# A table of places, in half ticks, for the side stages of a software-pipelined macaron block

### Which function is being tuned?

```python
x = x + 0.5 * ffn(layernorm(x), ...)
x = x + attn(layernorm(x), ...)
x = x + 0.5 * ffn(layernorm(x), ...)
# ffn: 3-tap conv -> 16-head softmax attention over 512 positions -> + residual, layernorm (c)
#      -> gate softmax over 8 experts, every expert relu(x w1 + b1) w2 + b2, summed by gate
#      -> + residual, layernorm (e)
# attn: dilated; q*k summed per head, softmax over 16 positions of a segment, * v, output product
```

### What does the change do?

The place of every stage other than scores, exponentials, PV and experts is looked up in one table; the walk goes in half ticks. 40 places move. The centre step of each layer norm and the last addition of a unit get places of their own. The operations are the same.

```diff
+AT = {
+    "f_load": -46, "f_stats": -47.5, "f_centre": -45, "f_rs": -43, "f_norm": -40, "f_xT": -35, "f_xh": -35,
+    "f_xl": -35, "f_conv": -28, "f_ch": -28, "f_cl": -28, "f_q": -26, "f_q1": -26, "f_q2": -26, "f_k": -23,
+    "f_k1": -23, "f_k2": -23, "f_qs": -24, "f_ks": -21.5, "f_v": -7, "f_vs": -7, "ctx0": 56, "ctx0T": 59.5,
+    "ctx0n": 60.5, "ctx1": 88.5, "ctx1T": 90.5, "ctx1n": 90.5, "cT": 94.5, "cTs": 94.5, "x1": 97.5, "x1p": 98,
+    "c_stats": 100, "c_centre": 101, "c_rs": 100, "c_norm": 103.5, "xnT": 109, "x1f": 109.5, "x1h": 109,
+    "x1l": 110.5, "gate": 111.5, "lg": 111.5, "eg": 112.5, "pr": 113.5, "prT": 118, "prTs": 116.5,
+    "gate_out": 119, "gate_in": 120, "e_load": 180, "e_T": 183, "e_t": 183, "e_stats": 184, "e_centre": 184,
+    "e_rs": 185, "e_zb": 183, "e_norm": 186, "e_zg": 187, "e_x": 187, "e_store": 190.5, "m_load": 0,
+    "m_stats": 2, "m_centre": 3, "m_rs": 3, "m_norm": 4.5, "m_xT": 9, "m_xh": 9, "m_xl": 10, "m_q": 11,
+    "m_mq": 11, "m_k": 14, "m_qk": 14, "m_s": 15, "m_sc": 15, "m_load2": 20, "m_ex": 21.5, "m_sum": 22,
+    "m_w": 23, "m_v": 24, "m_o": 24, "m_out": 32.5, "m_t": 32.5, "m_x": 33.5, "m_store": 32.5, "nm_split": -5,
+}
...
-            for t in range(TICKS):
-                if first and in_iteration(i0, 1):
-                    first(t + TICKS, Unit(i - 1, (parity - 1) % 2), t, i, i0)
-                if mid_tick and in_iteration(i0, "mid"):
-                    mid_tick(t, Unit(i - MID_FIRST, parity), i, i0)
+            for t in (h / 2 if h % 2 else h // 2 for h in range(2 * TICKS)):
+                for back in (0, -1):
+                    if mid_tick and in_iteration(i0, ("mid", back)):
+                        mid_tick(t + TICKS * back, Unit(i - back - MID_FIRST, parity), t, i, i0)
                 for back in (2, 1, 0, -1):
                     if in_iteration(i0, back):
                         unit_tick(t + TICKS * back, Unit(i - back, (parity - back) % 2), t, i, i0)
...
-                if T == 21 - TICKS:
+                if T == AT["f_stats"]:
                     wait(dve, s["f_in"], u.count(16, 16))
                     moments("f", u.n, lambda c: chunk(f_xn, c))
+                if T == AT["f_centre"]:
                     centre("f", u.n, f_xn)
...
-                if T - 58 in (0, 32):
-                    g = (T - 58) // 32
+                if T in CTX_EVICT:
+                    g = CTX_EVICT[T]
                     wait(act, s["a_pv"], u.count(16, 8 * g + 8))
...
-                if T + 2 in NM_AT:
-                    g = NM_AT[T + 2]
+                if T - AT["nm_split"] in NM_AT:
+                    g = NM_AT[T - AT["nm_split"]]
...
-                if T == 186:
+                if T == AT["e_zb"]:
 
                     wait(pool, s["e_in"], u.count(16, 16))
...
-            def first(T, u, t, i, i0):
-
-                if T == 110:
-                    wait_misc(pe, t, i, i0)
-                    wait(pe, s["c_xn"], u.count(1, 1))
...
+                if T == AT["xnT"]:
+                    wait_misc(pe, t, i, i0)
+                    wait(pe, s["c_xn"], u.count(1, 1))
```

More of the change, by code:

```diff
@@ L216, in macaron, with misc_use @@
         LAST_UNIT = UNITS - 1
-        misc_uses = sorted(
[L218 to L225, removed]
+        NM_AT = {19 + 16 * g: g for g in range(G)}
+        CTX_EVICT = {AT["ctx0"]: 0, AT["ctx1"]: 1}
+        CTX_TURN = {AT["ctx0T"]: 0, AT["ctx1T"]: 1}
+        CTX_NORM = {AT["ctx0n"]: 0, AT["ctx1n"]: 1}
+        def misc_use(op, free, per, k, mid=False):
+            at, back = AT[op] % TICKS, int(AT[op] // TICKS)
+            return at, ("mid", back) if mid else back, free, per, k
+        misc_uses = sorted(
+            [(at % TICKS, at // TICKS, "a_mr", 4, g + 1) for at, g in NM_AT.items()]
+            + [misc_use("ctx0T", "a_norm", 2, 1), misc_use("ctx1T", "a_norm", 2, 2), misc_use("cT", "c_cTs", 1, 1),
+               misc_use("x1", "c_x1p", 1, 1), misc_use("xnT", "c_x1h", 1, 1), misc_use("gate", "c_lg", 1, 1),
+               misc_use("prT", "c_prTs", 1, 1), misc_use("e_T", "e_t", 1, 1), misc_use("f_xT", "f_xl", 1, 1),
+               misc_use("f_conv", "f_cl", 1, 1), misc_use("f_q", "f_p2", 2, 1), misc_use("f_k", "f_p2", 2, 2),
+               misc_use("f_v", "f_vs", 1, 1)]
+            + [misc_use(op, free, 1, 1, mid=True) for op, free in
+               (("m_xT", "m_xl"), ("m_q", "m_mq"), ("m_k", "m_qk"), ("m_s", "m_sc"), ("m_v", "m_o"), ("m_out", "m_t"))],
             key=lambda use: use[0])
@@ L229, in in_iteration @@
         def in_iteration(i0, back):
-            if back == "mid":
-                return MID_FIRST <= i0 < MID_FIRST + B
+            if isinstance(back, tuple):
+                return MID_FIRST <= i0 - back[1] < MID_FIRST + B
             return 0 <= i0 - back <= LAST_UNIT
@@ L239, in wait_misc @@
                 if in_iteration(i0 - ago, b):
-                    u = i - ago - (MID_FIRST if b == "mid" else b)
+                    u = i - ago - (MID_FIRST + b[1] if isinstance(b, tuple) else b)
                     wait(pe, s[n], per * u + k)
@@ L247, in run, with walk @@
                 iteration(i, i % 2, i)
-        def walk(i, parity, i0, unit_tick, mid_tick=None, first=None):
-            for t in range(TICKS):
-                if first and in_iteration(i0, 1):
-                    first(t + TICKS, Unit(i - 1, (parity - 1) % 2), t, i, i0)
-                if mid_tick and in_iteration(i0, "mid"):
-                    mid_tick(t, Unit(i - MID_FIRST, parity), i, i0)
+        def walk(i, parity, i0, unit_tick, mid_tick=None):
+            for t in (h / 2 if h % 2 else h // 2 for h in range(2 * TICKS)):
+                for back in (0, -1):
+                    if mid_tick and in_iteration(i0, ("mid", back)):
+                        mid_tick(t + TICKS * back, Unit(i - back - MID_FIRST, parity), t, i, i0)
                 for back in (2, 1, 0, -1):
@@ L308, in wait_lo, with scale_out @@
                 wait(eng, s["h_lo"], u.count(32, k))
-        def end_block(eng, u):
+        def scale_out(eng, u):
             wait(eng, s["e_zn"], u.count(1, 1))
@@ L315, in end_block, with add_out @@
                 .then_inc(s["e_zg"], 1)
+        def add_out(eng, u):
             wait(eng, s["e_zg"], u.count(1, 1))
@@ L320, in macaron @@
         SPLIT_EVERY = TICKS // (2 * E)
-        NM_AT = {19 + 16 * g: g for g in range(G)}
-        CTX_AT = {60 + 32 * g: g for g in range(G // 2)}
         LOADS_AT = {-19: (0, 0, 0), -16: (1, 0, 0), -7: (0, 1, 0), -6: (1, 1, 0),
@@ L372, in tick @@
             def tick(T, u, t, i, i0):
-                for k, at in ((0, 40 - TICKS), (1, 43 - TICKS)):
+                for k, at in ((0, AT["f_qs"]), (1, AT["f_ks"])):
                     if T == at:
@@ L399, in tick @@
                         .then_inc(s["a_m_in"], 16)
-                if T == 119:
+                if T == AT["gate_out"]:
                     wait_sp(s["c_prTs"], u.count(1, 1))
@@ L414, in tick @@
                             .then_inc(s["gate_in"][e % GATE_RING], 16)
-                if T == 18 - TICKS and i0 >= 0:
+                if T == AT["f_load"] and i0 >= 0:
                     wait_sp(s["f_xT"], u.count(1, 0))
@@ L429, in tick @@
                     sp.dma_start(chunks(resid), src).then_inc(s["e_in"], 16)
-                if T == 191:
+                if T == AT["e_store"]:
                     wait_sp(s["e_x"], u.count(1, 1))
@@ L436, in ended_mids, with mid @@
                 return i - MID_FIRST + 1 if i0 < MID_FIRST + B else B
-            def mid(t, b, i, i0):
-                if t == 0:
+            def mid(T, b, t, i, i0):
+                if T == AT["m_load"]:
                     wait_sp(s["fills_in"], 32)
@@ L443, in mid @@
                     sp.dma_start(chunks(m_xn), rows_of(out, b.n % B)).then_inc(s["m_in"], 16)
-                if t == 20:
+                if T == AT["m_load2"]:
                     wait_sp(s["e_stored"], (i - 2) * 16)
                     sp.dma_start(chunks(resid), rows_of(out, b.n % B)).then_inc(s["m_in2"], 16)
-                if t == 33:
+                if T == AT["m_store"]:
                     wait_sp(s["m_x"], b.count(1, 1))
@@ L512, in tick @@
                     load_expert(t // SPLIT_EVERY + GATE_RING)
-                if T == 22 - TICKS:
+                if T == AT["f_rs"]:
                     inv_std("f", u.n)
@@ L525, in tick @@
                         .then_inc(s["a_n2"], 1)
-                if T == 100:
+                if T == AT["c_rs"]:
                     inv_std("c", u.n)
@@ L551, in tick, with mid @@
                                        ALU.add).then_inc(s["e_zb"], 1)
[L552 to L556, removed]
+                if T == AT["e_zg"] and i0 <= LAST_UNIT + 1:
+                    scale_out(pool, u)
+                if T == AT["e_x"] and i0 <= LAST_UNIT + 1:
+                    add_out(pool, u)
+            def mid(T, b, t, i, i0):
+                if T == AT["m_rs"]:
                     inv_std("m", b.n)
```

(132 more changed lines are left out.)

12 lines of the change are left out of this document (6 added, 6 removed).

### What did one profiled run look like?

How to read it: one execution, slowest core, us unless ns; L and a number is a source line. 1 busy time by engine, 2 the same in 40 slices (tenths; PEclk the granted TensorE clock), 3 DMA queues, 4 the chain that set the end, 5 groups by cost and what they waited for, 6 DMA issues and landing times. The chain is left out here.

```text
span 1698.9 us, 26990 instructions
## 1 busy us (share of the span) xinstructions
PE 1565.9 (92%) x8690; PEld 875.8 (52%) x8690; DVE 1181.0 (70%) x1885; ACT 1152.8 (68%) x1684; POOL 982.7 (58%) x925
## 2 busy tenths in 40 slices
PE   4888999999999999999999999999999999999986
PEld 2324555555555455554555545555554555554565
DVE  4766666767767777777677776777777767657475
ACT  2556767777777667676676766767666677776865
POOL 3412657666665657566575755757557566667233
PEclk7679999999999999999999999999999999999998
DMA  7523323241514323252241512425133231511010
GB/s 190 143 65 95 76 68 90 76 95 39 138 45 106 82 77 89 51 135 60 74 102 33 144 51 74 102 53 130 45 102 80 75 96 39 137 39 45 27 44 25
DMA packets 85853, 137.52 MB, mean 81 GB/s; under 512 B 8977, under 2 KB 49602, under 8 KB 81090
## 3 DMA queue, kind: packets, MB, share of 16 engines
q1 hardware_dynamic: 84434, 131.60, 30.2%
q0 software_dynamic: 1280, 4.20, 1.0%
HBM read 102.73 MB, written 32.77 MB: 80 GB/s over the span
## 5 line engine op out<-in xcount | busy, mean ns | idle before, releaser
L535 POOL TENSOR_TENSOR hidl<-hid,hidh 128x512 fp32r<-128x512 f32 x456 | 584.9, 1296 | 507.5 <-DVE hidh L780 321.9
L818 DVE TENSOR_REDUCE negmax<-score 128x2 f32<-128x1024 f32 x484 | 591.0, 1221 | 260.4 <-PE score L1003 257.4
L647 ACT ACTIVATE probs<-score 128x1024 f32<-128x1024 f32 x468 | 480.5, 1027 | 132.7 <-PE score L1023 130.7
L676 ACT ACTIVATE hid<-hid_y,cols 128x512 f32<-128x512 f32 x484 | 332.0, 686 | 180.7 <-PE hid_y L969 141.1
L1140 PE MATMUL ctx_ps<-probs,V 128*18 128x512 f32 x2048 | 276.8, 613 | 0.0
L1003 PE MATMUL score<-Kp,Qp 24*128 24x512 f32 x968 | 245.1, 501 | 29.4 <-DVE negmax L818 16.8
L1023 PE MATMUL score<-Qp,Kp 32*128 32x512 f32 (+1 forms) x1024 | 269.0, 506 | 3.4 <-ACT probs L640 3.3
L965 PE MATMUL hid_y<-x1h,w1h 128*128 128x512 f32 x484 | 232.5, 480 | 17.2 <-ACT hid L676 14.9
L673 ACT ACTIVATE hidh<-hid_y,cols 128x512 fp32r<-128x512 f32 x256 | 175.5, 686 | 76.7 <-PE hid_y L969 72.8
L543 POOL TENSOR_TENSOR yacc<-yacc,gated 128x512 f32<-128x512 f32 x128 | 176.3, 1377 | 65.5 <-DVE gated L796 65.5
L965 PE MATMUL hid_y<-hidh,w2h 128*128 128x512 f32 x512 | 206.5, 403 | 6.1 <-DVE gated L796 6.1
(11 more groups left out here) (184 smaller groups left out, 1905.8 us busy)
## 6 DMA issues: line engine op xcount, KB each, us to landing
gate_b<-gate_dram SPq DMA_DIRECT2D x128, 256.0 KB, 3.8
q_parts_dram<-q_parts SPq DMA_DIRECT2D x48, 256.0 KB, 3.0
k_parts_dram<-k_parts SPq DMA_DIRECT2D x48, 256.0 KB, 3.0
Qp<-q_parts_dram SPq DMA_DIRECT2D x64, 192.0 KB
Kp<-k_parts_dram SPq DMA_DIRECT2D x64, 192.0 KB
Qp<-q_parts_dram SPq DMA_DIRECT2D x32, 240.0 KB
Kp<-k_parts_dram SPq DMA_DIRECT2D x32, 240.0 KB
Qp<-q_parts_dram SPq DMA_DIRECT2D x32, 144.0 KB
```

Of the source, the lines that this page charges most:

```text
L535: pool.tensor_tensor(hidl[:, n % RING, :], hid[:, n % 2, :], hidh[:, n % RING, :].bitcast(F32), ALU.subtract).then_inc(s["h_lo"], 1)
L647: act.activation(probs[:, n % 2, 2 * j:2 * j + 2, :], score2[:], ACT.Exp, scale=SCALE)\
L676: act.activation(hid[:, n % 2, :], hid_bank(u, n), ACT.Relu, bias=col(n))\
L818: dve.tensor_reduce(negmax[:, g % 2, :, k % 8], banks_for_max(u.count(32, k))[:], AX.X, ALU.max, negate=True).then_inc(s["a_max"], 1)
```

### How fast was the old version?

| | before |
|---|---|
| median of 3 runs (lowest to highest) | 1699.45 us (1698.41 to 1703.68) |
| profiled execution, its time / span | 1700.64 us / 1698.9 us |
| TensorE busy | 1565.9 us (92%) |
| VectorE busy | 1181.0 us (70%) |
| ScalarE busy | 1152.8 us (68%) |
| GpSimd busy | 982.7 us (58%) |

### What did the forecast say?

TensorE was taken to bound the kernel, so only its waits could give time: 32 us saved, less new waits of 4 and 3 us, net 25 us, so 1674.5 us, in a range of 1656 to 1697 us.

### Faster or slower?

| | before | after |
|---|---|---|
| median | 1699.6 us | 1626.03 us |
| profiled span | 1698.9 us | 1624.4 us |
| TensorE busy | 1565.9 us (92%) | 1557.1 us (96%) |
| TensorE idle, span less busy | 133.0 us | 67.3 us |
| VectorE / ScalarE / GpSimd busy | 70 / 68 / 58% | 73 / 71 / 60% |

A forecast was written before the change was run, and what follows sets the result against it.

The forecast's parts named there:

- TensorE bounds this kernel; only its waits can give time.: Between 150 and 1600 us TensorE is nearly always busy; no work is removed, so only its waits can give time.
- x1l, 12.5 us: about 11 us go: Entry to the experts: x1n's transpose moves ahead of tick 45's PV product, hiding its evictions; about 11 of 12.5 us go.
- m_rows: all 8 us go: Mid stage: its score product moves from tick 20, right behind the row-maximum transposes, to 15; all of ScalarE's 8.2 us wait goes.
- f_xn: about 5 of 7.6 us go: Front stage: statistics start 4.5 ticks earlier, transpose 3 later; about 5 us go, the rest may return when VectorE awaits the load.
- hid, 14.9 us: about 5 us go: Wait for ScalarE behind GpSimd's closing block: the 1.74 us addition of b2 goes 3 ticks ahead; about 5 us go.
- negmax, 14.9 us: about 3 us go: Wait for VectorE's row maxima of the scores: shorter groups of statistics on VectorE save about 3 us.
- New waits: 7 us: x1 product close behind the mid's output, 4 us over 8 mids; first context eviction ahead of an exponential, 3 us over 16 units.
- The strongest way to slower: Both context evictions hold ScalarE and the exponentials for one PV each: 33.6 us, time 1708 us; chance of slower 0.10.
- a net of 25: Forecast gain: 32 us of waits removed less the new waits, net 25 us, so 1674.5 us.

### Why the prediction had the direction and missed the size

The main cause: TensorE bounded the kernel, and in the middle of the run (200 to 1500 us) it stood idle for 64.4 us, 0.2 to 1.5 us at a time, because the other engines reached the operation that it needed too late in their own order. Moving operations in those orders, with none added, took this idle time to 8.2 us. Over the whole run TensorE's idle time went from 133.0 to 67.3 us and its busy time from 1565.9 to 1557.1 us: 74.5 us of span, 73.6 us of the median. The Trainium skill, "TensorE: Matmul & The Clock Gate", section "Architectural detail: the array is 16× 32×32, not 1× 128×128", says that ScalarE and VectorE queues are strict FIFO. The trace agrees: with only the front statistics back in their old place, the row maximum again starts behind them and behind the mid's sum, and TensorE stops 1.12 us.

**"TensorE bounds this kernel; only its waits can give time."** Right. After, the other engines are at most 73% busy and TensorE 96%.

**"x1l, 12.5 us: about 11 us go" and "m_rows: all 8 us go".** Right in mechanism and size. x1l is VectorE's low part of the experts' input, m_rows ScalarE's copy of the row maxima. Between 200 and 1500 us, x1l went from 11.6 to 0 and m_rows from 8.2 to 0. With the transpose of x1n, its evictions and the gate put back alone the x1l wait was 11.6 us again; with the stages of the middle attention put back alone the m_rows wait was 8.1 us.

**"f_xn: about 5 of 7.6 us go".** All 7.6 us went. VectorE did not stop for the load of f_xn at its earlier place.

**"hid, 14.9 us: about 5 us go".** The mechanism was right, GpSimd's closing block of a unit ahead of what ScalarE's hid needs; the share was a discount with nothing behind it, taken from one stretch. Between 200 and 1500 us 13.5 us fell to 0.3 us, and with GpSimd's addition of b2 put back alone, three ticks later, the wait was 14.3 us and the kernel took 1639.35 us, 13.3 more. So one entry of the table carried all of this wait.

**"negmax, 14.9 us: about 3 us go".** Mis-sized: the statistics and centring of the front stage stood as one block behind tick 20, in the mids between the mid's maximum and its sum, and 11.0 us of the wait were there. All of it went. With only that block put back the kernel took 1640.17 us, 14.1 more, with 10.2 us of wait at the block. The rest of the negmax wait, 3.2 us, is not one for VectorE's own work: it follows the load at a mid's start, and grew to 5.7 us. So the net fall, 14.2 to 6.3 us, hides two waits that moved in opposite ways.

**Waits that the sum left out.** The waits for x1n at the maxima's transposes (4.5 us), for ctxT at the mid's output (2.0) and for xl at the context transpose (1.8) all went: 8.3 us. They were small rows of the same view.

**"New waits: 7 us".** Neither of the two charged came. After, no wait for the mid's output ahead of the x1 product is named, nor one for the exponentials between 200 and 1500 us. What grew instead was the late load, 2.5 us, which the sum did not have. The strongest way to slower, 33.6 us for two context evictions that hold ScalarE for a PV product, did not occur.

So the step that failed is the sum, in four terms: the shares of hid and of negmax that would go, the small rows left at nothing, and the new waits charged. The waits named in the middle of the run fell from 63.4 to 6.6 us: 56.8 us against a net of 25. Of the 31.8 us between them, 8.2 are hid, 4.9 negmax, 2.6 f_xn, 8.3 the rows left out, 7 the new waits charged, and 0.8 x1l and m_rows. The other 17.7 us of the span are 8.8 us of TensorE's busy time, and 8.9 us of idle time at the start, in the drain and in gaps that this view does not name.

**Do the parts add up?** Five kernels, each with one part of the moves put back, cost 113.1 us in all more than the changed one; with everything back it is 73.6. The profiled executions, cut into stretches, show where the parts exceed the whole (us more than after the change):

| put back | first two iterations | five without a mid | eight with a mid | last one and drain | span |
|---|---|---|---|---|---|
| b2 addition | -3.1 | 5.8 | 2.5 | 3.4 | 8.6 |
| x1n's transpose and the gate | 12.2 | 4.8 | 12.1 | 0.4 | 29.6 |
| middle attention | 7.2 | 0.0 | 23.0 | -1.4 | 28.7 |
| front stage, second context eviction, x1 | 7.7 | 7.5 | 23.2 | 0.0 | 38.4 |
| all other moves, the split of the maxima among them | 0.8 | 0.3 | 7.1 | 1.5 | 9.6 |
| sum of the five | 24.8 | 18.4 | 67.8 | 3.8 | 114.8 |
| everything | 4.4 | 18.0 | 47.1 | 5.0 | 74.5 |

Without a mid the parts add up. Half of the excess, 20 us, lies in the first two iterations, and there it follows the granted clock more than the places: from 36 to 186 us the mean clock was 0.70 with x1n's transpose and the gate put back (613 matmuls), 0.73 with the middle attention, 0.81 after the change (677), and 0.93 with the b2 addition (697), which was the quickest start of all. So the 28.2 us of the first of these are not a price of its moves, and four of its executions spread from 1644.66 to 1658.81 us. The other half, 21 us, lies in the mids. There a part in its old place clashes with its moved neighbours: the wait for ctxT is 8.9 us with the middle attention alone put back and was 2.0 us before, and a wait of 4.2 us for GpSimd's split of the maxima comes with the other moves alone. TensorE's waits behind late loads add 5 us to the sum of the five that everything put back does not have, and its busy time adds 6 us. Nothing here shows why the clock at the start differs from one execution to the next.

### What carries over to other kernels?

Where one engine is over 90% busy and its waits are many and short, add up the whole list of its waits and ask of each whether the change puts its releaser ahead of need; if it does, take the whole row, and discount only for a clash that can be pointed at. Look at the order of the engine that is waited for, not at its load: VectorE was 70% busy and yet late, because a 2 us block, in the mids with a 1.07 us sum behind it, stood between two maxima that had to come 3 us apart. A wait named for one engine can have two causes: look at each place where it occurs before giving it one price. When the price of a part is wanted, compare the lengths of iterations behind the start, not whole kernels. Move neighbours together, as one alone may cost more than it cost before: the ctxT wait went from 2.0 to 8.9 us.

### What did the runs show of the hardware?

A load became the next wait. The mid reads its rows back from DRAM; its unit stored them three iterations earlier, 277 us before in the first mid, so the load does not wait for that store. In all runs the load is issued 3.5 us ahead of the iteration's first row maximum, 0.6 us behind a store of other rows, and VectorE wants it 4.6 us after its issue.

It took a median of 5.3 us from issue to landing before and 6.5 us after (4.0 to 7.4), with the same bytes, and VectorE's wait for it grew from 5.3 to 13.3 us. With the b2 addition put back the load took 4.5 us, the wait was 2.8 us, and an iteration with a mid grew by 0.3 us where one without grew by 1.2. So most of what that late addition costs a mid comes back at the load. Why the landing varies was not tried.

How much of a late load reaches TensorE depends on what stands between the statistics and the next row maximum: with the centring in between, in the kernel before, all but 0.4 us (1.66 us give 1.29); with it behind the maximum, after the change, all but 1.1 us (2.48 us give 1.35).

At the start the granted clock changes between its two levels, 1.2 and 2.4 GHz: the mean from 36 to 186 us was 0.79 before, 0.81 after, 0.93 with the b2 addition put back and 0.70 with x1n's transpose and the gate put back. From 200 to 1500 us it was 1.00 in all of these, which is why the causes are read there.
